# Router logits taken from attention's output product and a product of x; raw rows stored, normalised after the FFN's gather

**Trace summary.** How to read it: one execution, slowest core, us unless ns; L and a number is a source line. 1 busy time by engine, 2 the same in 40 slices (tenths; PEclk the granted TensorE clock), 3 DMA queues, 4 the chain that set the end, 5 groups by cost and what they waited for, 6 DMA issues and landing times. The chain is left out here.

```text
span 994.9 us, 15331 instructions
## 1 busy us (share of the span) xinstructions
PE 719.9 (72%) x5345; PEld 510.2 (51%) x5345; DVE 500.0 (50%) x1398; ACT 303.9 (31%) x646; POOL 344.8 (35%) x441
## 2 busy tenths in 40 slices
PE   2999902698888984002499999993489999996293
PEld 1666501465555652002255555552478888886282
DVE  2566513477777764779111111101357778874184
ACT  1222201466666662002122222110534444420020
POOL 1000002233443442005534444222434465743166
PEclk9999955799999997555599999997589999997597
DMA  4466387867776223400525253213512221111572
GB/s 131 149 208 211 126 141 112 141 124 151 151 151 134 86 68 111 108 0 1 179 33 134 48 127 72 50 22 69 153 43 66 87 88 65 60 43 52 170 229 81
DMA packets 106666, 103.84 MB, mean 104 GB/s; under 512 B 17404, under 2 KB 102567, under 8 KB 106578
## 3 DMA queue, kind: packets, MB, share of 16 engines
q1 hardware_dynamic: 97344, 86.35, 34.0%
q0 software_dynamic: 9216, 16.43, 7.4%
q10 hardware_dynamic: 36, 0.15, 0.1%
HBM read 60.97 MB, written 42.22 MB: 104 GB/s over the span
## 5 line engine op out<-in xcount | busy, mean ns | idle before, releaser
L647 ACT ACTIVATE probs<-pb,b_key_cols 128x512 f32<-128x512 f32 x128 | 92.6, 777 | 33.4 <-PE pb L705 33.3
L564 DVE TENSOR_REDUCE neg_max<-pb 128x4 f32<-128x512 f32 x128 | 81.5, 678 | 37.2 <-PE pb L693 37.2
L1211 PE MATMUL pd<-w_dn,mid 128*128 128x256 f32 (+1 forms) x384 | 95.5, 395 | 0.8 <-issue 0.8
L1123 POOL DMA_INDIRECT scratch_resid<-y,s_idx x32 | 50.2, 1570 | 110.2 <-DVE y L1161 110.2
L1199 PE MATMUL pd<-gT,w_up 128*128 128x512 f32 (+1 forms) x192 | 87.2, 607 | 0.9 <-DVE gT L1145 0.9
L1211 PEld LDWEIGHTS pd<-w_dn,mid 128*128 128x128 f32 (+1 forms) x384 | 67.6, 189 | 27.0 <-issue 20.3
L1178 ACT ACTIVATE mid<-pd,b_up 128x512 f32<-128x512 f32 (+1 forms) x48 | 32.8, 686 | 132.6 <-PE pd L1199 132.6
L1161 DVE TENSOR_SCALAR y<-pd,gate 128x256 f32<-128x256 f32 x32 | 15.5, 484 | 87.9 <-PE pd L1211 77.7
L1199 PEld LDWEIGHTS pd<-gT,w_up 128*128 128x128 f32 (+1 forms) x192 | 33.5, 181 | 50.1 <-issue 50.1
L1145 DVE COPY gT<-pd 128x512 f32<-128x512 f32 x8 | 5.5, 691 | 90.8 <-PE pd L1188 90.8
L693 PE MATMUL pb<-ks,qs 49*128 49x128 bf16 x512 | 27.3, 231 | 29.8 <-DMA ks<-scratch_mask_row 17.7
(11 more groups left out here) (268 smaller groups left out, 1589.1 us busy)
## 6 DMA issues: line engine op xcount, KB each, us to landing
qs<-scratch_qparts SPq DMA_DIRECT2D x48, 128.0 KB
ks<-scratch_kparts SPq DMA_DIRECT2D x48, 128.0 KB
w_dn<-in_W_down SPq DMA_DIRECT2D x8, 640.0 KB
scratch_slots<-s_zero SPq DMA_DIRECT2D x1, 4160.0 KB, 15.8
g_rows<-scratch_slots SPq DMA_DIRECT2D x8, 520.0 KB, 5.6
x_in<-in_x SPq DMA_DIRECT2D x8, 512.0 KB, 4.6
c_in<-in_ctx SPq DMA_DIRECT2D x8, 512.0 KB, 5.6
scratch_qparts<-parts SPq DMA_DIRECT2D x16, 256.0 KB, 2.3
```

Of the source, the lines that this page charges most:

```text
L564: V.tensor_reduce(neg_max[:, h:h + 4], ps_s[b][:].rearrange("p (h k) -> p h k", h=4), AX.X, ALU.max, negate=True).then_inc(max_s, 1)
L647: A.activation(probs[2 * u + b][:], ps_st[b][:].rearrange("p (h q) -> p h q", h=4), ACT.Exp, bias=key_cols[:, 1, t:t + 1], scale=key_cols[ ...
L1123: pool.indirect_dma_start(out=T["resid"], out_offset=bass.IndirectOffsetOnAxis(ap=S["idx"][:, e, c:c + 1], axis=0), in_=y[e % 2][:, c, :], ...
L1211: ins = nc.tensor.matmul(here(c), mid[e % 2][m][0:n, c * P:(c + 1) * P], w_dn[e % 2][0:n, m, :], start=(m == 0), stop=(m == MT - 1))
```

**Old kernel.**

| what | us |
|---|---|
| median of 3 runs | 998.11 |
| profiled execution | 996.76 |
| its span | 994.9 |
| busy: TensorE, VectorE, ScalarE, GpSimd | 719.9, 500.0, 303.9, 344.8 |
| projections end, attention starts | about 131 |
| attention's last instruction, routing's first | 391.0, 392.1 |
| first gather of the experts | 478.7 |
| TensorE busy in 250 to 300 us | 43.2 of 50 |
| DMA share in 250 to 300 us | 0.77 |
| start of the Wo product in two following steps | 348.51, 354.63 |
| context products of one half tile (8) | 0.65 |
| routing's scores finished | 397.7 |

**Task.**

```python
x = x + tanh(g_xattn[0]) * L0_xattn(layernorm(x), ctx, ctx, mask, Wq, bq, ..., Wo, bo)   # 4096 rows of 256, 16 heads
x = x + tanh(g_ffn[0]) * L0_ffn(layernorm(x), Wr, br, W_up, b_up, W_down, b_down)
x = x + tanh(g_xattn[1]) * L1_xattn(layernorm(x), ctx, ...)
x = x + tanh(g_ffn[1]) * L1_ffn(layernorm(x), wg, W, b)

def L0_ffn(x, ...):
    logits = x @ Wr + br                       # 8 experts
    Sm = softmax(logits); G, idx = top_k(Sm.T, 512)
    out = silu(x[idx] @ W_up + b_up) @ W_down + b_down
    return zeros.at[idx].add(G * out)
```

**Modification.** The projections make x @ Wc per quad: Wr is centred once with a product of ones, eight products write the logits transposed, ScalarE copies them, TensorE transposes them back, and VectorE scales them by the row's standard deviation (since the product is of the normalised rows). Wo gets eight more columns, Wo @ Wc, made at the start of attention, and the residual tile gets eight more columns that hold the x part. Attention drops the layer norm's application, its transpose and the router's product; it keeps the moments of every tile and stores the raw rows twice. Routing makes all inverse deviations at once, scales and shifts the logits, and stores scale and shift behind each row (266 instead of 264 wide). The experts apply them to gathered rows before the transpose. The diff, cut:

```diff
+                dve.wait_ge(lg_ps, q + 1)
+                nc.vector.tensor_tensor(S["x_logits"][:, bass.ds(q * QUAD, QUAD), :],
+                                        ps_c[1][:, 0:P].rearrange("p (t c) -> p t c", c=SLOTW)[:, :, 0:EXPERTS],
+                                        std[par][:].unsqueeze(2).broadcast_to([P, QUAD, EXPERTS]), ALU.mult).then_inc(lg_s, 1)
...
+                    if h == 0:
+                        act.wait_ge(lgT_ps, q + 1)
+                        if not first:
+                            act.wait_ge(lg_ps, q)
+                        nc.scalar.activation(lgT[:], ps_c[0][:, 0:P], ACT.Copy).then_inc(lgT_s, 1)
...
-                    pe.wait_ge(ct_s, 2 * q)
+                    pe.wait_ge(lg_s, q)
...
+                if mid:
+                    pe.wait_ge(ones_s, 2)
+                    pe.wait_ge(wr_s, 16)
+                    for h in range(HALVES):
+                        ins = nc.tensor.matmul(ps_k[1][:, 0:EXPERTS], ones[:], wr[:, h, :], start=(h == 0), stop=(h == HALVES - 1))
+                    ins.then_inc(mid_ps, 1)
...
+                if mid:
+                    pe.wait_ge(mid_s, 2)
+                for h in range(HALVES):
+                    for t in range(QUAD):
+                        ins = nc.tensor.matmul(ps_c[0][t * SLOTW:(t + 1) * SLOTW, 0:P], S["wr_mid"][:, h, :], xT[par][:, h, t * P:(t + 1) * P],
+                                               start=(h == 0), stop=(h == HALVES - 1))
+                ins.then_inc(lgT_ps, 1)
                 for m in range(HALVES):
                     for h in range(HALVES):
                         ins = nc.tensor.matmul(ps_k[m][:], wk[:, h, m * P:(m + 1) * P], cT[par][:, h, :],
                                                start=(h == 0), stop=(h == HALVES - 1))
                 ins.then_inc(k_ps, 1)
+                pe.wait_ge(lgT_s, q + 1)
+                nc.tensor.transpose(ps_c[1][:, 0:P], lgT[:], ident[:]).then_inc(lg_ps, 1)
...
                     sp.wait_ge(x1_s, t + 1)
-                    sp.dma_start(x1_t[:, t - 1:t + 1, :], x1[p % 2][:]).then_inc(x1_out[p % 2], 16)
-                    sp.wait_ge(xn_s, t + 1)
-                    sp.dma_start(xn_t[:, t - 1:t + 1, 0:D], xn[p % 2][:]).then_inc(xn_out[p % 2], 16)
+                    sp.dma_start(x1_t[:, t - 1:t + 1, :], x1[p % 2][:, :, 0:D]).then_inc(x1_out[p % 2], 16)
+                    sp.dma_start(rows_t[:, t - 1:t + 1, 0:D], x1[p % 2][:, :, 0:D]).then_inc(x1_out[p % 2], 16)
...
-                if is_tile(t):
-                    pool.wait_ge(mom_s, t + 1)
-                    if t >= 1:
-                        pool.wait_ge(rstd_s, t)
-                    G.tensor_tensor(vareps[:], moments[t % 2][:, 1:2], S["eps"][:, 0:1], ALU.add).then_inc(ve_s, 1)
-                    pool.wait_ge(ve_s, t + 1)
-                    if t >= 1:
-                        pool.wait_ge(xn_s, t)
-                    G.tensor_tensor(rstd[:], vareps[:], S["minus_half"][:, 0:1], ALU.pow).then_inc(rstd_s, 1)
+                if is_tile(t) and t % 2:
+                    pool.wait_ge(x1_s, t + 1)
+                    G.tensor_copy(S["logits"][:, t - 1:t + 1, :], x1[t // 2 % 2][:, :, D:WIDE]).then_inc(raw_s, 1)
                 if is_tile(s + 1):
                     widen(s + 1)
                 if is_tile(s):
                     q = s // QUAD
                     pool.wait_ge(x_in_s[q % 2], 16 * (q // 2 + 1))
-                    G.tensor_tensor(x_res[q % 2][:, s % QUAD, :], x_res[q % 2][:, s % QUAD, :], bo[:], ALU.add).then_inc(xb_s, 1)
+                    if s >= 2 * QUAD:
+                        pool.wait_ge(x1_s, s - 2 * QUAD + 1)
+                    G.tensor_tensor(x_res[q % 2][:, s % QUAD, D:WIDE], S["x_logits"][:, s, :], bo[:, D:WIDE], ALU.add).then_inc(xb_s, 1)
+                    G.tensor_tensor(x_res[q % 2][:, s % QUAD, 0:D], x_res[q % 2][:, s % QUAD, 0:D], bo[:, 0:D], ALU.add).then_inc(xb_s, 1)
...
-                V.bn_stats(stats[:], x1[t // 2 % 2][:, t % 2, :]).then_inc(stats_s, 1)
-                settle(nc, S, dve, stats_s, t + 1)
                 if t >= 2:
-                    dve.wait_ge(ve_s, t - 1)
-                V.bn_aggr(moments[t % 2][:], stats[:]).then_inc(mom_s, 1)
-
-            def norm(t):
-                dve.wait_ge(rstd_s, t + 1)
-                if t >= 4:
-                    dve.wait_ge(xnT_ps, t - 3)
-                    dve.wait_ge(xn_out[t // 2 % 2], 16 * (t // 4))
-                V.tensor_scalar(xn[t // 2 % 2][:, t % 2, :], x1[t // 2 % 2][:, t % 2, :], moments[t % 2][:, 0:1], rstd[:],
-                                ALU.subtract, ALU.mult).then_inc(xn_s, 1)
-
-            def logits_out(t):
-                dve.wait_ge(lg_ps, t + 1)
-                V.tensor_tensor(S["logits"][:, t, :], ps_lg, br[:], ALU.add).then_inc(lg_s, 1)
+                    dve.wait_ge(mom_s, t - 1)
+                V.bn_stats(stats[t % 2][:], x1[t // 2 % 2][:, t % 2, 0:D]).then_inc(stats_s, 1)
+
+            def moments(t):
+                dve.wait_ge(stats_s, t + 1)
+                V.bn_aggr(S["moments"][:, t, :], stats[t % 2][:]).then_inc(mom_s, 1)
+
+            def router_columns():
+                dve.wait_ge(w_s, 80)
+                V.tensor_copy(bo_many[:], bo_col[:].unsqueeze(2).broadcast_to([P, HALVES, P])).then_inc(many_s, 1)
+                dve.wait_ge(ext_ps, 1)
+                for h in range(HALVES):
+                    V.tensor_copy(wo[:, h, D:WIDE], ps_ext[:, h * EXPERTS:(h + 1) * EXPERTS]).then_inc(ext_s, 1)
+                V.tensor_copy(bo[:, D:WIDE], ps_ext[:, 2 * EXPERTS:]).then_inc(ext_s, 1)
...
-                if is_tile(s - 3):
-                    logits_out(s - 3)
                 if is_tile(s - 2):
                     residual(s - 2)
-                if is_tile(s - 2):
                     statistics(s - 2)
                 if is_tile(s + 2):
                     row_max(s + 2, 0)
+                if s == -1:
+                    router_columns()
                 if is_tile(s - 2):
-                    norm(s - 2)
+                    moments(s - 2)
...
-                t = s - 2
-                if is_tile(t):
-                    act.wait_ge(xnT_ps, t + 1)
-                    if t >= 1:
-                        act.wait_ge(lg_ps, t)
-                    A.activation(xnT[:], ps_xnT.rearrange("p (h t) -> p h t", h=HALVES), ACT.Copy).then_inc(xnT_s, 1)
...
-                        pe.wait_ge(xnT_s, t)
+                        pe.wait_ge(x1_s, t)
...
-                t = s - 2
-                if is_tile(t):
-                    pe.wait_ge(xn_s, t + 1)
-                    for h in range(HALVES):
-                        ins = M.transpose(ps_xnT[:, h * P:(h + 1) * P], xn[t // 2 % 2][:, t % 2, h * P:(h + 1) * P], ident[:])
-                    ins.then_inc(xnT_ps, 1)
...
-                t = s - 2
-                if is_tile(t):
-                    pe.wait_ge(xnT_s, t + 1)
-                    pe.wait_ge(attn_s, min(t + 2, TILES))
+                if s == -1:
+                    pe.wait_ge(many_s, 1)
                     for h in range(HALVES):
-                        ins = M.matmul(ps_lg, xnT[:, h, :], wr[:, h, :], start=(h == 0), stop=(h == HALVES - 1))
-                    ins.then_inc(lg_ps, 1)
-
-
-ROW0 = D + EXPERTS
+                        for k in range(HALVES):
+                            M.matmul(ps_ext[:, h * EXPERTS:(h + 1) * EXPERTS], woT[:, k, h * P:(h + 1) * P], S["wr_mid"][:, k, 0:EXPERTS],
+                                     start=(k == 0), stop=(k == HALVES - 1))
+                    for k in range(HALVES):
+                        ins = M.matmul(ps_ext[:, 2 * EXPERTS:], bo_many[:, k, :], S["wr_mid"][:, k, 0:EXPERTS],
+                                       start=(k == 0), stop=(k == HALVES - 1))
+                    ins.then_inc(ext_ps, 1)
...
+            nc.gpsimd.memset(small[:], LN_EPS).then_inc(small_s, 1)
+            pool.wait_ge(small_s, 1)
+            nc.gpsimd.tensor_tensor(vareps[:], S["moments"][:, :, 1], small[:], ALU.add).then_inc(ve_s, 1)
+            pool.wait_ge(ve_s, 1)
+            nc.gpsimd.memset(small[:], -0.5).then_inc(small_s, 1)
+            pool.wait_ge(small_s, 2)
+            nc.gpsimd.tensor_tensor(affine[:, :, 0], vareps[:], small[:], ALU.pow).then_inc(rstd_s, 1)
...
+            dve.wait_ge(rstd_s, 1)
+            V.tensor_tensor(S["logits"][:], S["logits"][:], affine[:, :, 0:1].broadcast_to([P, TT, E]), ALU.mult).then_inc(lg_s, 1)
+            dve.wait_ge(lg_s, 1)
+            V.tensor_tensor(S["logits"][:], S["logits"][:], S["br"][:].unsqueeze(1).broadcast_to([P, TT, E]), ALU.add).then_inc(lg_s, 1)
+            V.scalar_tensor_tensor(affine[:, :, 1], S["moments"][:, :, 0], -1.0, affine[:, :, 0], ALU.mult, ALU.mult).then_inc(shift_s, 1)
+            dve.wait_ge(lg_s, 2)
+            lg = S["logits"][:]
+            V.tensor_reduce(tmax[:], lg, AX.X, ALU.max).then_inc(mx_s, 1)
+            dve.wait_ge(mx_s, 1)
```

(117 more changed lines are left out.)

12 lines of the change are left out of this document (5 added, 7 removed).

**Effect.** The kernel now needs 0.93% more time.

The kernel became slower: 1008.78 us (median of 9 runs, 1004.19 to 1009.84) against 998.61 us (10 runs, 997.14 to 1001.76), ratio 1.0093 with a 95% interval of 1.0076 to 1.011. The profiled execution has a span of 1008.1 us against 994.9 us.

| landmark | before, us | after, us | later by |
|---|---|---|---|
| attention's first memset on GpSimd | 133.5 | 149.6 | 16.1 |
| first Wo product | 187.8 | 203.9 | 16.1 |
| last residual of attention | 386.1 | 394.3 | 8.2 |
| routing's first instruction | 392.1 | 399.0 | 6.9 |
| scores finished | 397.7 | 409.6 | 11.9 |

A forecast was written before the change was run, and what follows sets the result against it. The prediction took the kernel as a string of stages whose changes add up: -20 - 3 + 1.5 + 14 + 5.3 + 0.6 = -1.6 us, so 996.5 us, range 986 to 1006.

The forecast's parts named there:

- the same bytes must now pass in less time, so I take 6 us off: -20 us: Attention loop: 0.8 us gained a step, 26 us over 32 tiles, less 6 us for waits on moved maxima: -20 us.
- Projections, "+14 us": Projections: later q product +1.2 us in seven quads, small products 0.6 us in eight, first centring about 1 us: +14 us.
- Routing, "5.3 us later": Routing's start: GpSimd's power over 32 columns takes about 5.3 us; with the affine steps the scores come 5.3 us later.
- Drain -3: Drain behind the attention loop: it loses one normalise and product chain, -3 us.
- start +1.5: Start: router columns and one more weight cost +1.5 us.
- first gather +0.6: FFN's start: the first gather is followed by a normalise, +0.6 us.
- The rival named beforehand: Attention loop meets the DMA queue, gains only 0.4 us a step: 1004 us; chance of any slower result 0.36.

**Why the prediction was wrong.**

Forecast were 996.5 us (986 to 1006) and a small gain; measured were 1008.78 us, outside the range, and a loss of 9 to 10 us. The main cause of the measured loss is the product of x in the projections: with this product, its copy, its transpose and its scaling left out (the x part of the logits was zero then), the kernel took 992.05 us, which is less than the 998.61 us of before. It costs 14 us, and attention's gain, that should have covered it, came to 8 us. The cost was forecast nearly right, the gain was not: forecast were 20 us, and these missing 12 us are about the whole miss.

- **The failed step: "the same bytes must now pass in less time, so I take 6 us off: -20 us".** The shorter step was sized rightly: 5.3 us forecast, 5.25 measured, 0.87 us less than before. The 6 us taken off for the DMA should have been about 19. Each group of four tiles brings a stack load in two halves, and the maxima of a tile, which pass through a small DMA, release TensorE only 5 to 6 us after they are issued while such a load runs. That was so before too; there the step of 6.12 us hid all but 0.4 to 1.1 us of it. The shorter step hides less: the wait grew to about 3 us, five times, 15.4 us in all. What I left out altogether came on top: after such a wait TensorE's granted clock falls to 0.50, and the next step takes 6.5 to 7.9 instead of 5.25 us, another 10 us in all, of which 3.2 are second waits for maxima. The kernel before had 6.7 us of the kind, so 18.7 us of the gain are lost. With the stack loads left out from the fourth group of four tiles on (the tiles then worked on the first three groups' stacks), the loop took 161.8 us against 188.9 us of the kernel before without them, so the loads are what eats the gain.
- **The reason given with it, that the same bytes must pass in less time, is not what the runs show.** The DMA engines had time to spare: with the loads cut into four pieces the DMA share over the loop was 0.64, with DMA engines idle after the wait, and still the waits stayed (1007.36 us). All long waits that were looked at fell on a move with much in flight around it. Whether the place in the queue or the sharing of the DMA engines delays it stays open: with the move issued by GpSimd on another queue the kernel took 1056.41 us, but that run also moved the loads closer together and had waits with no load in the way.
- **Projections, "+14 us".** Right in its mechanism; measured 16. The step from k product to q product grew by 1.07 us (1.2 forecast) and the small products take 0.64 us. The two together are 1.7 of the 1.85 us by which a quad (512 rows) grew, from 12.99 to 14.84 us.
- **Routing, "5.3 us later".** The power over 32 columns took 5.46 us (5.3 forecast), and the scores came 5.0 us later, counted from routing's first instruction. The two durations of before, 548 ns for 1 and 1010 ns for 4 columns, carried this.
- **Drain -3, start +1.5, first gather +0.6.** Measured: about -1.3 behind the last residual, nothing at the start (from attention's first instruction to the first Wo product it is 54.3 us before and 54.4 after; the router columns are made at 178 to 181 us), and +0.6 from gather to first up product.
- **The rival named beforehand** (the compressed loop meets the DMA queue and gains 0.4 us a step, 1004 us) was the right kind, and the loop did still worse than it: 8 us in 31 steps, 0.26 us a step.

**What to carry to other kernels.**

When work is taken from a loop, write down for each small transfer that a step waits for how long it takes from issue to release at its worst, and compare that with the room that the shorter step leaves; the wait on it before the change tells only what stuck out of the old, longer step. Count such a wait of TensorE twice, once as itself and once as the slower step behind it: here waits of 2.5 to 3.5 us were followed by a granted clock of 0.50, and a step behind them with no wait of its own took 7.3 us instead of 5.25. And work moved off a loop into a busy stage is paid in full there: in the projections TensorE had been busy for 71.7 of 75 us, and the small products and the lengthened chain behind them came out nearly whole, 1.85 us a quad.

**What the runs showed that was not expected.**

- A pair of 4 KB moves that GpSimd issued on a queue of its own, 0.46 us ahead of a stack load on SyncE's queue, released TensorE 6.4 us after its issue (247.62 to 254.01). A queue of its own did not keep it short.
- In the changed kernel the DMA engines had a share of 1.15 to 1.17 and moved only 112 to 127 GB/s while stack loads ran (249 to 259 us), whereas the window at 243 to 245 us, with no stack load running, had 355 GB/s at a share of 1.01. Share and bytes are two measures.
- Cutting the same loads in four pieces gave the kernel before 7 us in the median (two of its five times, 998.74 and 1000.40 us, show none of it), and the changed kernel 1 to 3 us (1007.36 us): a placement of transfers that suits one step length need not suit another.
